# Graph propagation with a layer norm: row sums through transposes, later rows summed flat, a wider ring of split buffers

## The chip, the cores and the metric

The kernel runs on one core of a Trainium2 chip. The metric is the device time of one execution in microseconds (us); lower is better. Five engines run their own instruction queues and meet at semaphores: TensorE (PE: matmuls and transposes into PSUM, the accumulator memory), VectorE (DVE), ScalarE (ACT), GpSimd (POOL) and SyncE (SP), which here issues every DMA. On-chip tensors lie in SBUF with 128 partitions.

## The reference

With `x` of 8192 x 128, `adj` of 8192 x 8192 and one scalar `lambda_`, all float32:

```python
lambda_max = 1.0 + relu(lambda_)
alpha, beta = (2.0 * lambda_max - 2.0) / lambda_max, 2.0 / lambda_max
Ak = alpha * I + beta * adj
d = where(isinf(Ak.sum(axis=1) ** -0.5), 0.0, Ak.sum(axis=1) ** -0.5)
out = layernorm(x + d[:, None] * (Ak @ (d[:, None] * x)))
```

The matrix is 256 MB. Every row's sum is needed before any product with that row's `x` can be made, because the columns are scaled by the same `d`.

## The kernel before

**Blocks.** `adj` is cut into 16 x 16 blocks of 512 x 512 (1 MB each); block (r, c) holds the rows of panel r and the columns of panel c. A load brings one block into one of 17 slots (`slot0` to `slot16`, L412). **Products.** Block (r, c) times `y` of panel c is accumulated for panel r (`product`, L438). A block is four 128 x 512 quarters, two to a half. A plain half is float32 (L457, two matmuls shown for each quarter). A split half is cheaper on TensorE: ScalarE rounds the half into a buffer `hi` (L727), VectorE writes the rest in place as `slot_r` (L548), and TensorE makes three reduced-precision passes for each quarter with `y_hi` and `y_lo` (L469, L471, L473). In this text a product has no, one or two split halves; "half-split" means one of the two. There are four `hi` buffers (`HI_BUFS`): ScalarE may write one again when TensorE has multiplied the half that used it.

**Panels and banks.** Products of rows 12 to 15 stay in PSUM (`resident`); those of rows 0 to 11 go through three banks `prod` and are added to `acc` by VectorE (`gather`, L554). Column 0 of each 128-wide piece of `y` is one, so row 0 of the product of a block (r, c) with c < r also carries that block's row sums; only the blocks with c >= r have to be summed apart, and they are the "ups" of row r.

**Steps.** Step t (0 to 15) multiplies blocks with `y` of panel t, and meanwhile sums the ups of row t + 1, from which `y` of panel t + 1 is made. An up is either **held** (VectorE sums it, L538 to L542, and its slot keeps it until its product, so it is loaded once) or **flat** (ScalarE sums a second copy laid out by rows, L734, the slot comes free at once, and the block is loaded again for its product). `choose` (L143) holds up to 12 blocks at a time. When the ups are done VectorE folds the partial sums (`fold`, L561), TensorE sums them over partitions with four matmuls against a column of ones (`row_sums`, L477), VectorE scales (`scale`), GpSimd takes the power, and VectorE makes `y`, `y_hi` and `y_lo` (`ready`). The last step, 15, also takes the blocks that were left over; after the last block of a panel its sum is transposed (`turn`, L483), VectorE adds `x` and takes the layer norm's statistics (L615 to L624), GpSimd makes the scales, ScalarE normalises (L751), and SP stores.

**Order.** `Step.arrange` writes one list of ups and products for each step, and every engine walks it; VectorE is kept two items behind with its gathers (`LAG`). `split_quota` decides how many halves of a step are split. `place` gives each load, in the order of use, the free slot whose last user ends first; SP issues the loads in that order, and each waits until the last user of its slot is done (L405 to L412). In step 14 five slots are set aside for the end.

Of the kernel before, what the change touches and what calls it, by code (L numbers as in the profile page):

```python
# [32 lines left out]
LOAD_US = 2.49  # L33

# [25 lines left out]
class Item:  # L60


    def __init__(self, r, blocks):
        self.r, self.blocks = r, blocks
        self.g = self.bank = self.resident = None


class Step:


    def __init__(self, t, np_, kept, places):
# [55 lines left out]
class Plan:  # L127
# [13 lines left out]
    def choose(self, np_):  # L141
# [3 lines left out]
        for d in range(np_):  # L145
            for r in range(np_ - d):
                span = range(r, r + d + 1)
                if d < BAND or all(load[s] < HELD_MAX for s in span):
                    held.add((r, r + d))
                    for s in span:  # L150
                        load[s] += 1
        return held

    def split_quota(self, st):
# [6 lines left out]
        vector = 0.6 * gathers + 2.4 * len(st.sums) + (6.0 if st.ups else 2.7 * self.np_)  # L161
        tensor = 3.41 * products + (2 if st.ups else 0.64 * self.np_)
        even = int((tensor - vector) / 1.557)
        if st.t < self.np_ // 2:
            even = min(even, int((tensor - LOAD_US * loads + 6) / 0.427))
        return max(0, min(2 * products, even))

    def number(self):
# [4 lines left out]
        self.gathers = []  # L173
        pos = 0
        for st in self.steps:
            quota = self.split_quota(st)
            forced = [b for x in st.items for b in x.blocks if b.c < st.t]
            free = sum(len(x.blocks) for x in st.items) - len(forced)
            quota, done = max(0, min(quota - 2 * len(forced), 2 * free)), 0
            for kind, e in st.order:  # L180
# [10 lines left out]
                elif kind == "mul":  # L191
                    if e.r >= self.np_ - RESIDENT:
                        e.resident = e.r - (self.np_ - RESIDENT)
                    else:
                        e.g = len(self.gathers)
                        self.gathers.append(e)
                        e.bank = e.g % BANKS
                    for b in e.blocks:
                        b.m = len(self.products)
                        self.products.append(b)  # L200
                        if b.c < st.t:
# [4 lines left out]
                        for h in range(2 - split, 2):  # L206
                            b.halves.append((h, len(self.halves)))
                            self.halves.append(2 * b.m + h + 1)
                        if split:
# [7 lines left out]
                        if b.c == b.r - 1:  # L217
                            self.last_lower[b.r] = e
        final = self.steps[-1]
        rotating = [x for x in final.items if x.g is not None]  # L220
        self.first_final = rotating[0].g
        for i, x in enumerate(rotating):
            x.bank = i % 2

    def bank_free(self, x):

        if x.g >= self.first_final:
            return max(self.first_final, x.g - 1)
        return x.g - (BANKS - 1)

    def place(self):
# [3 lines left out]
        self.epi = None  # L235
# [36 lines left out]
def gnn_resnorm(nc, x, adj, flat, lam, out):  # L272
# [6 lines left out]
    PARTS = max((p[1] + 1 for r, n in flat_of.items() for j in range(n) for p in flat_parts(j, n)), default=1)  # L279
    sums_to = {st.t + 1: sum(len(v.sums) for v in plan.steps if v.t <= st.t) for st in plan.steps}  # L280
# [10 lines left out]
    with ExitStack() as ctx:  # L291
# [16 lines left out]
        ones = sb("ones", [P, 1])  # L308
# [9 lines left out]
        flat_all = sb("flat_all", [P, K])  # L318
        base = sb("base", [P, K])
        d_all = sb("d_all", [P, NP * K])  # L320
        d_sq = sb("d_sq", [P, NP * K])
# [31 lines left out]
        y_ready = sem("y_ready")  # L353
        hi_ready = sem("hi_ready")
# [22 lines left out]

        def panel(r):
# [5 lines left out]
        def turned(e):  # L384
            return row_ps[:, :] if e % 2 else prod[:, 2 * 512:3 * 512]

        def wait_load(eng, b):
            eng.wait_ge(slot_loaded[b.slot], 16 * b.round)

# [9 lines left out]
        def _(sp):  # L399
# [14 lines left out]
            def load_own(e, x):  # L414
                before = plan.epi_before[e // K]
                if before.m is not None:
                    sp.wait_ge(multiplied, 2 * before.m + 2)
                else:
                    sp.wait_ge(summed, before.sum_no + 1)
# [23 lines left out]
        def _(pe):  # L443
            def product(x, b):
# [3 lines left out]
                pe.wait_ge(y_ready, b.c + 1)  # L448
# [13 lines left out]
                for h, n in b.halves:  # L462
                    pe.wait_ge(lo_ready, n + 1)
                    for j in range(2):
# [3 lines left out]
                        hi_k = hi[:, n % HI_BUFS, j * W:(j + 1) * W]  # L468
# [8 lines left out]
            def row_sums(r):  # L477
                pe.wait_ge(folded, r + 1)
                for k in range(K):
                    mm = pe.matmul(row_ps[:, k:k + 1], part[:, k:W:K], ones[:, :], start=True, stop=True)  # L480
                mm.then_inc(row_summed, 1)

            def turn(e):  # L483
# [5 lines left out]
                if e == 0:  # L489
                    pe.wait_ge(ident_set, 1)  # L490
# [24 lines left out]
        def _(dve):  # L515
# [8 lines left out]
            link(nc.vector.memset(ones[:, :], 1.0))  # L524
# [19 lines left out]
            def split_lo(b):  # L544
                for h, n in b.halves:
# [3 lines left out]
                                            hi[:, n % HI_BUFS, :].bitcast(F32), ALU.subtract).then_inc(lo_ready, 1)  # L549

            def gather(x):
                if x.resident is None:
                    dve.wait_ge(multiplied, 2 * x.blocks[-1].m + 2)
# [6 lines left out]

            def fold(r):  # L561
# [4 lines left out]
                dve.wait_ge(summed, sums_to[r])  # L566
                ins = nc.vector.tensor_tensor(part[:, :W], part[:, :W], part[:, W:], ALU.add)  # L567
                if r >= 1:
                    link(ins)
                    x = plan.last_lower[r]  # L570
                    if x.resident is None:
                        gather_to(x.g + 1)
                        dve.wait_ge(gathered, x.g + 1)
                        lower = panel(r)
                    else:
                        dve.wait_ge(multiplied, 2 * x.blocks[-1].m + 2)
                        lower = bank(x)
                    ins = nc.vector.tensor_tensor(part[0:1, :W], part[0:1, :W], lower[0:1, :], ALU.add)
                ins.then_inc(folded, 1)

            def scale(r):
                dve.wait_ge(row_summed, r + 1)
                if flat_of[r]:
                    link(nc.vector.scalar_tensor_tensor(rs[:, 0, :], row_ps[:, 0:K], beta, base[:, :],
                                                        ALU.mult, ALU.add))
# [213 lines left out]
```

## Time and profile before

| | us |
|---|---|
| median of three runs (991.74 to 994.9) | 991.91 |
| the profiled execution | 991.68 |
| span of its trace | 989.9 |
| TensorE busy | 852.6 |
| VectorE busy | 647.4 |
| ScalarE busy | 443.6 |

The span is what the trace covers, from the first instruction to the last; 1.8 us of the profiled execution lie around it. Matmuls are pipelined and their ends are modelled, so what one costs TensorE is read from the starts of neighbours, not from its own duration. A landmark of each step is its `row_sums`: those of row 8 start at 531.9 us, of row 9 at 582.1, of row 10 at 633.8, of row 11 at 685.1, and the last product of step 14 ends at 842.9.

### The profile page before, as it was taken

What the parts mean: (1) busy time and instruction counts of PE and PEld (TensorE: products, weight loads), DVE (VectorE), ACT (ScalarE), POOL (GpSimd) and SP (SyncE); (2) the same over time, 40 slices, a digit from 0 to 9 for tenths busy, and PEclk for the clock granted to TensorE, in tenths of its full rate; (3) what the DMA queues carried; (4) which work ended last, traced back from release to release, by engine and by line L of the source; (5) the groups of instructions that cost most, each with busy time, mean ns of one, the idle gap of its engine ahead of it and who ended that gap; (6) DMA issues with size and microseconds to landing.
All of it is one profiled execution on the core that took longest, in us unless ns stands there. A gap on an engine that the chain in (4) does not pass through costs nothing.

```text
span 989.9 us, 8187 instructions
## 1 busy us (share of the span) xinstructions
PE 852.6 (86%) x2760; PEld 519.8 (53%) x2760; DVE 647.4 (65%) x915; ACT 443.6 (45%) x521; POOL 121.8 (12%) x124
## 2 busy tenths in 40 slices
PE   0087797897997989998998999999999989989995
PEld 0032342343453555565665666656656667567773
DVE  0411521413325777978878798897778877798995
ACT  6442043051341827465464645343322445467773
POOL 3000000000000000000000000000000000963442
PEclk9999999999999999999999999999999999999998
DMA  8999999999999999999999999897978829957961
GB/s 362 420 420 420 419 420 419 420 419 421 403 421 419 394 422 404 421 381 420 370 415 356 393 376 377 318 355 268 354 285 308 335 110 387 405 218 313 356 261 42
DMA packets 54328, 357.05 MB, mean 361 GB/s; under 512 B 6160, under 2 KB 6160, under 8 KB 12304
## 3 DMA queue, kind: packets, MB, share of 16 engines
q1 hardware_dynamic: 54288, 356.54, 90.2%
q8 instruction: 22, 0.36, 0.1%
q14 instruction: 18, 0.15, 0.0%
HBM read 352.32 MB, written 4.19 MB: 360 GB/s over the span
## 4 chain that ended last, share of the span: by engine, by line
PE 53%; DMA 24%; DVE 15%; issue 3%; ACT 3%; SPq 1%; POOL 0%; ACTq 0%; POOLq 0%; DVEq 0%
DMA slot<-adj_dram 19%; PE prod L457 16%; PE resident L457 9%; PE prod L469 7%; PE prod L471 6%; PE prod L473 6%; DMA slot<-flat_dram 5%; DVE slot_r L548 5%; DVE part L542 3%; DVE part L541 3%; PE row_ps L480 3%; PE resident L469 2%; PE resident L471 2%; PE resident L473 2%; ACT slot L734 1%
## 5 line engine op out<-in xcount | busy, mean ns | idle before, releaser
L727 ACT ACTIVATE hi<-slot 128x1024 fp32r<-128x1024 f32 x260 | 270.5, 1055 | 311.4 <-DMA slot<-adj_dram 151.3
L548 DVE TENSOR_TENSOR slot_r<-slot,hi 128x1024 fp32r<-128x1024 f32 x260 | 317.3, 1245 | 74.1 <-ACT hi L727 73.3
L457 PE MATMUL prod<-slot,y 128*128 128x512 f32 x720 | 331.4, 598 | 32.1 <-DMA slot<-adj_dram 27.6
L734 ACT ACTIVATE slot<-slot 128x2048 f32<-128x2048 f32 (+3 forms) x96 | 141.8, 1478 | 198.7 <-DMA slot<-flat_dram 198.4
L457 PEld LDWEIGHTS prod<-slot,y 128*128 128x128 f32 x720 | 134.8, 191 | 177.3 <-issue 167.9
L469 PE MATMUL prod<-hi,y_hi 128*128 128x512 f32 x408 | 196.8, 482 | 14.9 <-DVE slot_r L548 14.6
L554 DVE TENSOR_TENSOR acc<-acc,prod 128x512 f32<-128x512 f32 x167 | 113.5, 682 | 98.9 <-PE prod L457 89.6
L471 PE MATMUL prod<-slot_r,y_hi 128*128 128x512 f32 x408 | 160.9, 394 | 0.0
L473 PE MATMUL prod<-hi,y_lo 128*128 128x512 f32 x408 | 160.0, 392 | 0.0
L457 PE MATMUL resident<-slot,y 128*128 128x512 f32 x288 | 133.7, 598 | 14.8 <-DMA slot<-adj_dram 14.8
L469 PEld LDWEIGHTS prod<-hi,y_hi 128*128 128x128 f32 x408 | 77.2, 189 | 59.7 <-issue 34.3
L471 PEld LDWEIGHTS prod<-slot_r,y_hi 128*128 128x128 f32 x408 | 77.1, 189 | 31.7 <-issue 19.1
L457 PEld LDWEIGHTS resident<-slot,y 128*128 128x128 f32 x288 | 52.9, 190 | 69.5 <-issue 67.0
L473 PEld LDWEIGHTS prod<-hi,y_lo 128*128 128x128 f32 x408 | 77.0, 189 | 18.7
L541 DVE TENSOR_TENSOR part<-part,slot 128x1024 f32<-128x1024 f32 x48 | 59.2, 1234 | 40.1 <-DMA slot<-adj_dram 39.6
L692 POOL TENSOR_TENSOR rs<-rs,neg_half 128x4 f32<-128x4 f32 x16 | 16.1, 1009 | 521.4 <-DVE rs L589 521.4
L469 PE MATMUL resident<-hi,y_hi 128*128 128x512 f32 x112 | 57.9, 517 | 15.3 <-DVE slot_r L548 15.3
L480 PE MATMUL row_ps<-ones,part 128*128 128x1 f32 x128 | 29.0, 348 | 48.7 <-DVE part L567 48.7
L542 DVE TENSOR_TENSOR part<-part,slot 128x1024 f32<-128x1024 f32 x48 | 58.8, 1225 | 1.6
L538 DVE TENSOR_TENSOR part<-slot 128x1024 f32<-128x1024 f32 x16 | 20.5, 1279 | 58.4 <-DMA slot<-adj_dram 58.3
L480 PEld LDWEIGHTS row_ps<-ones,part 128*128 128x128 f32 x128 | 31.4, 325 | 50.5 <-DVE part L567 48.7
L687 POOL TENSOR_TENSOR xin<-xin 128x508 f32<-128x508 f32 x16 | 20.7, 1296 | 260.7 <-DMA xin<-x_dram 260.6
(61 smaller groups left out, 415.4 us busy)
## 6 DMA issues: line engine op xcount, KB each, us to landing
slot<-adj_dram SPq DMA_DIRECT2D x256, 1024.0 KB, 10.7
slot<-flat_dram SPq DMA_DIRECT2D x72, 1024.0 KB, 12.6
xin<-x_dram SPq DMA_DIRECT2D x16, 256.0 KB, 5.2
slot<-x_dram SPq DMA_DIRECT2D x16, 256.0 KB, 6.5
out_dram<-slot SPq DMA_DIRECT2D x16, 256.0 KB, 8.8
lam_sb<-lam_dram SPq DMA_DIRECT2D x1, 0.5 KB, 3.0
```

The source lines that it names most:

```text
L457: mm = pe.matmul(bank(x), y[:, p, k * D:(k + 1) * D], slots[b.slot][:, k * W:(k + 1) * W], start=(begins and done == 1), stop=(last and do ...
L469: pe.matmul(bank(x), y_hi[:, q, cols], hi_k, start=(begins and done == 1), stop=False, skip_group_check=x.resident is not None)
L471: pe.matmul(bank(x), y_hi[:, q, cols], slots_r[b.slot][:, k * W:(k + 1) * W], start=False, stop=False, skip_group_check=x.resident is not ...
L473: mm = pe.matmul(bank(x), y_lo[:, q, cols], hi_k, start=False, stop=(last and done == K), skip_group_check=x.resident is not None)
L480: mm = pe.matmul(row_ps[:, k:k + 1], part[:, k:W:K], ones[:, :], start=True, stop=True)
L541: link(nc.vector.tensor_tensor(part[:, :], part[:, :], src[:, :HALF], ALU.add))
L542: nc.vector.tensor_tensor(part[:, :], part[:, :], src[:, HALF:], ALU.add).then_inc(summed, 1)
L548: nc.vector.tensor_tensor(slots_r[b.slot][:, cols], slots[b.slot][:, cols], hi[:, n % HI_BUFS, :].bitcast(F32), ALU.subtract).then_inc(lo_ ...
L554: nc.vector.tensor_tensor(panel(x.r), panel(x.r), bank(x), ALU.add).then_inc(gathered, 1)
L687: nc.gpsimd.tensor_tensor(v[:, :, 1:], v[:, :, 1:], v[:, :, 0:1].to_broadcast([P, K, D - 1]), ALU.subtract).then_inc(x_centred, 1)
L727: nc.scalar.activation(hi[:, n % HI_BUFS, :], slots[b.slot][:, h * HALF:(h + 1) * HALF], ACT.Copy).then_inc(hi_ready, 1)
L734: ins = nc.scalar.activation(part_of, part_of, ACT.Copy, accum_out=flat_sum[:, b.r, k, j:j + 1])
```

## The change

1. **Row sums (all rows).** The four matmuls with ones become four transposes of `part` into `row_ps`, followed by a sum over 128 columns on VectorE (`row_all`). 2. **Rows 11 to 15 flat.** `choose` holds no up of a row from 11 on; for these rows ScalarE sums all ups, nothing is folded, VectorE copies row 0 of the last lower product (`low_row`), and the four transposes are of one partition. 3. **Split quota.** Its constants are new, so halves move between steps. In the last step the leftovers of rows 10 to 15 now come first. 4. **Eight hi buffers.** From the first split half of step 11 on, two slots serve as four more `hi` buffers. `place` takes them out of the rotation at the first load of a block that step 11 or a later one multiplies; that is block (8, 11), held, loaded in step 7. 5. **`y_parts`.** Plain halves wait for `y` alone, split halves for `y_hi` and `y_lo`.

What the plan then holds (loads are 1 MB each; before / after):

| step | products | split halves | sums held | sums flat | loads |
|---|---|---|---|---|---|
| -1 to 6 | 112 / 112 | 65 / 55 | 36 / 36 | 64 / 64 | 188 / 188 |
| 7 | 16 / 16 | 21 / 21 | 4 / 4 | 4 / 4 | 20 / 20 |
| 8 | 16 / 16 | 21 / 21 | 4 / 4 | 3 / 3 | 19 / 19 |
| 9 | 16 / 16 | 20 / 19 | 5 / 5 | 1 / 1 | 17 / 17 |
| 10 | 16 / 16 | 20 / 28 | 5 / 0 | 0 / 5 | 16 / 16 |
| 11 to 14 | 39 / 30 | 49 / 45 | 10 / 0 | 0 / 10 | 32 / 33 |
| 15 | 41 / 50 | 64 / 90 | 0 / 0 | 0 / 0 | 36 / 50 |
| all | 256 / 256 | 260 / 279 | 64 / 49 | 72 / 87 | 328 / 343 |

```diff
@@ Step @@
+        if row == np_:
+            again.sort(key=lambda x: (x.r < np_ - RESIDENT - 2, x.r))
...
@@ Plan.choose @@
-            for r in range(np_ - d):
+            for r in range(min(np_ - d, FLAT_FROM)):
...
@@ Plan.split_quota @@
-        vector = 0.6 * gathers + 2.4 * len(st.sums) + (6.0 if st.ups else 2.7 * self.np_)
-        tensor = 3.41 * products + (2 if st.ups else 0.64 * self.np_)
-        even = int((tensor - vector) / 1.557)
+        vector = 0.6 * gathers + 2.44 * len(st.sums) + (6.2 if st.ups else 2.4 * self.np_)
+        tensor = 3.41 * products + (1 if st.ups else 0.64 * self.np_)
+        even = int((0.97 * tensor - vector) / 1.43)
...
@@ Plan @@
+    def hi_buf(self, n):
+
+        return n % HI_BUFS if n < self.wide_half else (n - self.wide_half) % (HI_BUFS + 2 * WIDE_SLOTS)
...
+        wide = {b for st in self.steps if st.t >= WIDE_FROM for x in st.items for b in x.blocks}
...
+            if self.wide is None and b in wide:
+                self.wide = sorted(free, key=freed)[:WIDE_SLOTS]
+                self.wide_before = [last[s] for s in self.wide]
+                free -= set(self.wide)
...
@@ TensorE @@
+                n = P if held_sums[r] else 1
                 for k in range(K):
-                    mm = pe.matmul(row_ps[:, k:k + 1], part[:, k:W:K], ones[:, :], start=True, stop=True)
+                    mm = pe.transpose(row_ps[:, k * P:k * P + n], part[:n, k:W:K], ident[:n, :n])
                 mm.then_inc(row_summed, 1)
...
-                pe.wait_ge(y_ready, b.c + 1)
+                if len(b.halves) < 2:
+                    pe.wait_ge(y_ready, b.c + 1)
...
                 for h, n in b.halves:
+                    pe.wait_ge(y_parts, b.c - SPLIT_FROM + 1)
                     pe.wait_ge(lo_ready, n + 1)
...
@@ VectorE @@
+                if held_sums[r]:
+                    link(nc.vector.tensor_reduce(row_all[:, :], by_k(row_ps[:, :]), AXIS.X, ALU.add))
+                    row = row_all[:, :]
+                else:
+                    row = row_ps[:, 0:W:P]
...
@@ ScalarE @@
-                    if n >= HI_BUFS:
-                        act.wait_ge(multiplied, plan.halves[n - HI_BUFS])
-                    nc.scalar.activation(hi[:, n % HI_BUFS, :], slots[b.slot][:, h * HALF:(h + 1) * HALF],
+                    if plan.hi_user[n] is not None:
+                        act.wait_ge(multiplied, plan.halves[plan.hi_user[n]])
+                    elif plan.hi_buf(n) >= HI_BUFS:
+                        slot_free(act, plan.wide_before[(plan.hi_buf(n) - HI_BUFS) // 2])
+                    nc.scalar.activation(hi_part(n), slots[b.slot][:, h * HALF:(h + 1) * HALF],
                                          ACT.Copy).then_inc(hi_ready, 1)
```

SP's loads in step 8, for the products of rows 13, 14, 15, 0, 1 and 2, before:

```order
L412 DMA slot8<-adj_dram 128x2048
L412 DMA slot11<-adj_dram 128x2048
L412 DMA slot5<-adj_dram 128x2048
L412 DMA slot16<-adj_dram 128x2048
L412 DMA slot12<-adj_dram 128x2048
L412 DMA slot8<-adj_dram 128x2048
```

And the first five of the same products with the change:

```order
L452 DMA slot9<-adj_dram 128x2048
L452 DMA slot16<-adj_dram 128x2048
L452 DMA slot8<-adj_dram 128x2048
L452 DMA slot9<-adj_dram 128x2048
L452 DMA slot16<-adj_dram 128x2048
```

A slot came round every five loads and now comes round every three: 12 slots are held here, and two more are out of the rotation.

VectorE in step 11, where the sums of row 12 end, before (`part<-part,slot` is a sum of a held block, L567 and L578 are the fold):

```order
L554 TENSOR_TENSOR acc<-acc,prod 128x512
L541 TENSOR_TENSOR part<-part,slot 128x1024
L542 TENSOR_TENSOR part<-part,slot 128x1024
L567 TENSOR_TENSOR part<-part 128x512
L578 TENSOR_TENSOR part<-part,resident 1x512
```

The same place with the change:

```order
L587 TENSOR_TENSOR slot_r<-slot,hi 128x1024
L595 TENSOR_TENSOR acc<-acc,prod 128x512
L621 TENSOR_REDUCE flat_all<-flat_sum 128x4
L622 TENSOR_SCALAR base<-flat_all,coef 128x4
L616 COPY part<-resident 1x512
L587 TENSOR_TENSOR slot_r<-slot,slot_r 128x1024 x2
```

The sums of held blocks and the fold are gone; a small reduction of ScalarE's sums and the copy of one partition stand there, and `slot_r<-slot,slot_r` is a split half whose hi buffer lies in a slot.

## Rows read from the trace of the kernel before

**Rows 1.** Windows: stretch, us, busy (count) by engine, TensorE clock, DMA share, GB/s.

```profile
0.00:531.90 531.90, 424.20 (x1198) 227.91 (x1198) 267.35 (x339) 220.74 (x254) 27.19 (x29) 0.99 1.00 410
531.90:582.10 50.20, 47.72 (x167) 31.27 (x167) 41.72 (x50) 26.51 (x32) 2.81 (x2) 1.00 0.95 375
582.10:633.80 51.70, 50.20 (x179) 33.60 (x179) 46.04 (x54) 24.65 (x29) 2.30 (x2) 1.00 0.93 358
633.80:685.10 51.30, 48.73 (x169) 32.55 (x167) 44.02 (x49) 20.15 (x20) 2.04 (x2) 0.97 0.84 307
685.10:842.90 157.80, 152.15 (x535) 100.90 (x533) 125.01 (x155) 61.13 (x59) 10.09 (x10) 1.00 0.80 297
842.90:989.90 147.00, 129.58 (x522) 93.53 (x520) 123.28 (x270) 90.47 (x130) 77.37 (x80) 0.97 0.67 264
```

**Rows 2.** Timeline of TensorE, steps 10 and 12: start, us, operation, count.

```profile
710.84 3.60 PE L457 MATMUL resident<-slot,y 128*128 128x512 f32 x8
714.27 1.88 PE L457 MATMUL prod<-slot,y 128*128 128x512 f32 x4
...
717.37 1.88 PE L457 MATMUL prod<-slot,y 128*128 128x512 f32 x4
...
764.49 0.40 PE L469 MATMUL prod<-hi,y_hi 128*128 128x512 f32 x1
...
767.26 0.40 PE L469 MATMUL prod<-hi,y_hi 128*128 128x512 f32 x1
```

**Rows 3.** Timeline of TensorE, row sums of row 10 and a turn.

```profile
633.67 1.80 PE L480 MATMUL row_ps<-ones,part 128*128 128x1 f32 x8
635.33 1.96 PE L457 MATMUL resident<-slot,y 128*128 128x512 f32 x4
...
853.71 0.64 PE L495 MATMUL prod<-ident,acc 128*128 128x128 f32 x4
854.18 1.88 PE L457 MATMUL resident<-slot,y 128*128 128x512 f32 x4
```

**Rows 4.** Groups of instructions by shape: count, busy us, mean ns, idle before.

```profile
L541 DVE TENSOR_TENSOR part<-part,slot 128x1024 f32<-128x1024 f32 x48 | 59.2, 1234 | 40.1 <-DMA slot<-adj_dram 39.6
L727 ACT ACTIVATE hi<-slot 128x1024 fp32r<-128x1024 f32 x260 | 270.5, 1055 | 311.4 <-DMA slot<-adj_dram 151.3 <-PE prod L473 110.9 <-PE resident L473 48.3
L734 ACT ACTIVATE slot<-slot 128x2048 f32<-128x2048 f32 x50 | 95.5, 1909 | 174.9 <-DMA slot<-flat_dram 174.8
```

**Rows 5.** Chain of waits, start of step 14: start, us, what.

```profile
804.79 4.79 DMA slot<-adj_dram
```

**Rows 6.** Timeline of TensorE, the same place: idle before and its releaser in brackets.

```profile
809.72 1.96 PE L457 MATMUL resident<-slot,y 128*128 128x512 f32 x4 [2.18 <-DMA slot<-adj_dram]
812.47 0.50 PE L469 MATMUL resident<-hi,y_hi 128*128 128x512 f32 x1 [0.80 <-DVE slot_r L548]
```

**Rows 7.** DMA issues in 480 to 640 us: count, KB, median us to landing.

```profile
slot<-adj_dram SPq DMA_DIRECT2D x47, 1024.0 KB, 7.4
```

**Rows 8.** The same in 640 to 700 us.

```profile
slot<-adj_dram SPq DMA_DIRECT2D x18, 1024.0 KB, 4.8
```

**Rows 9.** Timeline of ScalarE in step 8: a flat sum waits for its block.

```profile
550.61 1.06 ACT L734 ACTIVATE slot<-slot 128x1024 f32<-128x1024 f32 x1 [2.25 <-DMA slot<-flat_dram]
```

**Rows 10.** VectorE's line 548: min/median/max ns; 885 to 970 us, then 842.9 to 865 us.

```profile
L548 DVE TENSOR_TENSOR slot_r<-slot,hi x48: 1190/1220/1228, 887.0 to 969.0; 128x1024 fp32r<-128x1024 f32 x48
...
L548 DVE TENSOR_TENSOR slot_r<-slot,hi x6: 1704/2041/2104, 843.8 to 861.4; 128x1024 fp32r<-128x1024 f32 x6
```

**Rows 11.** Timeline of GpSimd at the start of the last step.

```profile
842.45 21.91 POOL L698 TENSOR_TENSOR slot<-slot,own 128x512 f32<-128x512 f32 x16 [15.58 <-DVEq L649]
```

**Rows 12.** Timeline of VectorE in the last step: statistics, then four split halves.

```profile
913.01 1.12 DVE L615 SCALAR_TENSOR_TENSOR slot<-prod,nbr,slot 128x127 f32<-128x127 f32 x4
...
915.36 4.60 DVE L548 TENSOR_TENSOR slot_r<-slot,hi 128x1024 fp32r<-128x1024 f32 x4
919.88 0.68 DVE L554 TENSOR_TENSOR acc<-acc,prod 128x512 f32<-128x512 f32 x1
```

More of the change, by code:

```diff
@@ L195, in number @@
                         e.g = len(self.gathers)
+                        e.before = next((v.g for v in reversed(self.gathers) if v.r == e.r), None)
                         self.gathers.append(e)
@@ L218, in number @@
                             self.last_lower[b.r] = e
+        self.wide_half = next(n for n, v in enumerate(self.half_step) if v >= WIDE_FROM)
+        last = {}
+        self.hi_user = []
+        for n in range(len(self.halves)):
+            self.hi_user.append(last.get(self.hi_buf(n)))
+            last[self.hi_buf(n)] = n
         final = self.steps[-1]
@@ L279, in gnn_resnorm @@
     PARTS = max((p[1] + 1 for r, n in flat_of.items() for j in range(n) for p in flat_parts(j, n)), default=1)
+    held_sums = {st.t + 1: len(st.sums) for st in plan.steps}
     sums_to = {st.t + 1: sum(len(v.sums) for v in plan.steps if v.t <= st.t) for st in plan.steps}
@@ L414, in load_own @@
             def load_own(e, x):
[L415 to L419, printed above, removed]
+                slot_free(sp, plan.epi_before[e // K])
                 sp.dma_start(own_x(e), x_rows[x.r * P:(x.r + 1) * P, :]).then_inc(xe_loaded[e], 16)
@@ L559, in gather_to, with low_row @@
                     gather_count[0] += 1
+            def low_row(r):
+                x = plan.last_lower[r]
+                if x.resident is None:
+                    gather_to(x.g + 1)
+                    dve.wait_ge(gathered, x.g + 1)
+                    lower = panel(r)
+                else:
+                    dve.wait_ge(multiplied, 2 * x.blocks[-1].m + 2)
+                    lower = bank(x)
+                if held_sums[r]:
+                    dve.wait_ge(summed, sums_to[r])
+                    return nc.vector.tensor_tensor(part[0:1, :W], part[0:1, :W], lower[0:1, :], ALU.add)
+                dve.wait_ge(row_summed, r)
+                return nc.vector.tensor_copy(part[0:1, :W], lower[0:1, :])
             def fold(r):
@@ L565, in fold @@
                     nc.vector.tensor_scalar(base[:, :], flat_all[:, :], beta, alpha, ALU.mult, ALU.add)
[L566 to L578, printed above, removed]
+                if held_sums[r]:
+                    dve.wait_ge(summed, sums_to[r])
+                    ins = nc.vector.tensor_tensor(part[:, :W], part[:, :W], part[:, W:], ALU.add)
+                    if r >= 1:
+                        link(ins)
+                        ins = low_row(r)
+                else:
+                    ins = low_row(r)
                 ins.then_inc(folded, 1)
@@ L738, in stage @@
                 if x.resident == 0:
[L739 to L743 removed]
+                    slot_free(act, plan.epi_before[K])
                 act.wait_ge(multiplied, 2 * x.blocks[-1].m + 2)
@@ L771, in _ @@
             for f, end in ends.items():
+                if end + 1 >= len(final_blocks) and final_items[f].resident is not None:
+                    stage(final_items[f])
                 if end + NORM_LAG >= len(final_blocks):
```

76 lines of the change are left out of this document (45 added, 31 removed).

## The prediction

> **What bounds the kernel now.** Read the windows first [rows 1]: the span cut at landmarks, with each engine's busy time and the DMA share. Up to 531.9 us the DMA engines are full (share 1.00, 410 GB/s). The 208 loads of steps -1 to 7 are 218 MB, which at that rate are the 531.9 us: the queue sets the time, and no engine does. Between 531.9 and 685.1 the share falls from 0.95 to 0.84 while TensorE is busy for nearly all of it; from 685.1 on TensorE alone is near full (152.15 of 157.8, 129.58 of 147.0), and VectorE stands close behind it in the last stretch (123.28).
>
> Since matmuls overlap, TensorE's prices are read from starts [rows 2]: a plain product takes 714.27 - 710.84 = 3.43 us, a half-split one 3.10, a fully split one 2.77, so a split half saves 0.33. Row sums take 1.66 and a turn of four transposes 0.47 [rows 3]. With these I add up TensorE's work in each stretch; the rest of the stretch is lost in waits. Counts come from the plan's lists.
>
> **The change part by part.**
>
> *To 531.9 us: nothing.* Steps -1 to 7 have the same 208 loads. Row sums shorter by 1.19 us and ten split halves fewer lie under the queue. If the queue weren't the limit, eight row sums would give 9.5 us; I take 0, plus or minus 2.
>
> *531.9 to 685.1 (153.2 us): loses 12.8.* Both kernels have 46 products here and three row sums. Before: 46 x 3.43 - 59 x 0.33 + 3 x 1.66 = 143.3, so 9.9 are lost. After: 46 x 3.43 - 62 x 0.33 + 3 x 0.47 = 138.7, if the new transposes cost what a turn costs. But 12 of the 17 slots are held, and the two slots for hi buffers leave the rotation in step 7, four steps before they are used: five slots turn round before, three after. A load can start only when the product that used its slot has ended. The nearest row for a late load is the start of step 14 before, where one was issued with one product to go: it landed 4.79 us after the release [rows 5], TensorE stood still for 2.18 and 0.80 [rows 6], and lone loads take 4.8 in the median [rows 8]. With three slots, the second half of a step gives each load two products, 6.2 us. That covers 4.8. A split half is ready after 4.8 + 1.06 (ScalarE [rows 4]) + 1.22 (VectorE [rows 10]) = 7.1 us; a half-split product needs it only after its plain half, at 7.9, and doesn't wait, a fully split one waits 0.9, or 0.3 to 0.4 where the row sums or a plain stretch lie between. There are seven of these in steps 7 to 9: 4.7 us.
>
> At a step's start two loads fall to each product. Step 8: the load for its first product has one product to go (2.8, and 0.9 of the wait just counted), so TensorE waits 1.1, and 0.6 for the split half. The next flat block is issued when step 7 ends and lands 4.8 later; ScalarE takes about 2.3 for a flat block (1.91 in one piece [rows 4]; most come in two, and 2.3 is my estimate), in order, ahead of the rounding of the next held product: 3.1 more. A flat block already kept ScalarE waiting there with five slots [rows 9]. The next two products wait 0.4 and 1.7. Sum 6.9. Step 9, with one flat block, and sums of 2.5 us on VectorE [rows 4] in ScalarE's place: 1.1 + 0.6 + 0.8 + 0.8 + 1.0 = 4.3. Step 10, with five flat blocks and fully split products: 1.1 + 0.6 + 4.9 + 1.7 + 1.8 + 1.3 = 11.4. Total 4.7 + 22.6 = 27.3; the stretch becomes 166.0. I let these waits take the place of the 9.9 lost before, because both are TensorE waiting for a block or its split half. Bounds: -4.6 (138.7 + 9.9, if short leads cost nothing) to +36 (below).
>
> The page "DMA: Bandwidth & Descriptors" of the Trainium skill, section "Anatomy of one DMA — SWDGE (gpsimd) path", fits 2.0 us plus bytes over 436 GB/s, which would be 4.4 us for a 1 MB load, for another queue than this one. By it each of some 13 waits would be 0.4 shorter and the stretch would lose 8 instead of 12.8; the measured 4.8 is used.
>
> *685.1 to 842.9 (157.8 us): gains 41.2.* Rows 12 to 15 have no held sums, so no held blocks come due: 47 products become 38, with 59 split halves in both; nine products move to the last step. Before: 161.2 - 19.5 + 6.6 = 148.3, lost 9.5. After: 130.3 - 19.5 + 0.8 = 111.6; four transposes of one partition aren't in the trace, and lie between 0 and a turn's 0.47, so 0.2 each. Held slots come free, so loads lead by 17 us and more and the 3.0 of rows 6 goes; ten sums leave VectorE, and 10 flat blocks of about 2.3 come to ScalarE, busy for 61.13 of 157.8 [rows 1]. I take 5 lost: 116.6. Bounds of the loss, 0 and 12: gains of 46 and 34.
>
> *842.9 to 989.9 (147 us): loses 22.3.* TensorE before: 41 x 3.43 - 64 x 0.33 + 16 x 0.47 = 127.0; 20 are waits and the tail after the last product. After: 50 x 3.43 - 90 x 0.33 + 7.5 = 149.3, plus the same 20: 169.3. Cover for it: VectorE gets 26 more halves at 1.13 (four in 919.88 - 915.36 [rows 12]); 90 x 1.13 + 16 x 2.35 (statistics of a panel, 915.36 - 913.01) + 12 gathers of 0.6 = 146.5, just under TensorE. DMA: 50 loads at 2.5 us are 125, covered. Eight hi buffers let ScalarE run further ahead; before, that wait cost VectorE little, so 0. Bounds: 18 to 40.
>
> *At nothing:* `y_parts` frees plain halves earlier by the two instructions that make `y_hi` and `y_lo`, but TensorE still has two to five products of the old step to do there; without these the gain would be about 1 a step. The reduction over 512 columns, 0.6 if a pass over 1024 takes 1.22 [rows 10], sits on VectorE beside TensorE's products; if it were on the path in all eleven rows that have it, it would cost 7.
>
> **Sum:** 0 + 12.8 - 41.2 + 22.3 = -6.1. The span goes from 989.9 to 983.8; 1.8 us lie around it in the profiled execution (991.68), so 985.6. The median of the runs, 991.91, is 0.2 above that execution.
>
> **Rivals.**
>
> A. *Short leads cost nothing*: waits at one load lengthen the lead of the next ones, and the ring settles. Then the second stretch gains 4.6: 968. For it: 6.2 against 4.8 us. Against: rows 6, where exactly this cost 3.0. 0.22.
>
> B. *The ring of three starves the queue, slower than before.* If loads land as in 480 to 640 us (7.4 [rows 7]) instead of 4.8, three products take 7.4 + 3.1 = 10.5 instead of 9.3, which over some 20 products is 8, and six late loads at the step starts cost 2.6 more each, 16: +24, 1009. It decides from a landing time of 5.8 us, where the sum passes 994.9. Against it: 7.4 comes from loads that queue behind others, and here fewer are under way. 0.12.
>
> C. *VectorE sets the last step.* While GpSimd multiplies for 21.91 us [rows 11], a split half on VectorE takes 2.04 instead of 1.22 [rows 10]. Before there were six; if VectorE has no slack, 11 fit into that time and cost 9: 155.5 against TensorE's 149.3, and the end comes 6 later, 992. The page "SBUF — State Buffer", section "SBUF: two separate sides", of the Trainium skill speaks of an exclusive lock for the whole instruction; by that VectorE would lose up to all 21.9 us, 168.4 in all, and the time would be 1005. The rows show a slowing by two thirds and not a stop. 0.13.
>
> D. *The flat rows do not shorten steps 11 to 14*, since ScalarE sums five to one flat blocks in order ahead of its rounding: at 2.3 x 10 on the path the third stretch gains 18 only, 1009. 0.03.
>
> **How the numbers follow.** The sum has 0.50; within its bounds (976 to 996) 0.32 lies below 988.9, 0.10 within 0.3% of 991.9 (988.9 to 994.9, about what a measurement tells from no change) and 0.08 above. A adds 0.22 to faster. B adds 0.01 to same and 0.11 to slower, C 0.03, 0.05 and 0.05, D 0.01 to same and 0.02 to slower. Faster 0.57, same 0.17, slower 0.26. The range runs from 964, which takes in most of A, to 1000; it leaves out B, D and the edges of A and C, some 0.19.
>
> **What would show it.** Row sums 9, 10 and 11 some 54, 55 and 57 us apart; TensorE waiting for `slot<-adj_dram` and `slot_r` at the starts of steps 8, 9 and 10, most of all under the second flat block of step 10; the DMA share below 0.9 there; 117 us from row 11's sums to the last product of step 14; then 169 to the end, with VectorE and TensorE both near full. The prediction is wrong if the row sums of rows 8 to 11 keep their old distance (A), if TensorE waits for nearly every load in steps 7 to 9 (B), or if VectorE is without gaps while TensorE waits for it in the last step (C).

## The result, and the profile after

| | before | after |
|---|---|---|
| median of 20 runs each, same chip, us | 992.72 | 995.99 |
| range, us | 990.89 to 998.16 | 993.75 to 999.93 |
| span of the profiled execution, us | 989.9 | 996.6 |

The ratio is 1.0029, with a 95% interval of 1.0018 to 1.0039: the changed kernel is a little slower, where 0.6% faster was forecast. The range, 964 to 1000, held the time.

The windows of the changed kernel, cut at the same landmarks as [rows 1] (row sums of rows 8, 9, 10 and 11, and the last product of step 14); columns are the window, its length, each engine's busy time with its count, the granted clock of TensorE, the DMA share and the rate:

```profile
core 0: us, PE busy (x) PEld busy (x) DVE busy (x) ACT busy (x) POOL busy (x), PEclk, DMA share, GB/s
0.00:526.50 526.50, 419.09 (x1144) 213.32 (x1145) 262.46 (x336) 209.66 (x243) 25.03 (x29) 0.99 1.00 411
526.50:586.90 60.40, 50.51 (x163) 31.90 (x162) 41.51 (x50) 24.98 (x31) 2.04 (x2) 0.94 0.85 316
586.90:645.40 58.50, 50.93 (x173) 31.55 (x172) 47.02 (x55) 22.71 (x28) 2.04 (x2) 1.00 0.82 306
645.40:701.60 56.20, 47.55 (x171) 32.18 (x170) 38.28 (x47) 35.18 (x41) 2.04 (x2) 0.94 0.87 336
701.60:821.20 119.60, 116.97 (x443) 80.94 (x442) 100.26 (x136) 83.44 (x99) 12.49 (x9) 1.00 1.01 411
821.20:996.60 175.40, 156.28 (x645) 116.75 (x644) 158.16 (x300) 111.25 (x152) 86.25 (x80) 0.97 0.75 292
```

Set against before and the prediction, in us:

| stretch | before | predicted change | after | change | miss |
|---|---|---|---|---|---|
| to row sums 8 | 531.9 | 0 | 526.5 | -5.4 | -5.4 |
| row sums 8 to 11 | 153.2 | +12.8 | 175.1 | +21.9 | +9.1 |
| row sums 11 to last product of step 14 | 157.8 | -41.2 | 119.6 | -38.2 | +3.0 |
| last step | 147.0 | +22.3 | 175.4 | +28.4 | +6.1 |
| span | 989.9 | -6.1 | 996.6 | +6.7 | +12.8 |

The medians are 3.3 us apart, the spans 6.7: the profiled execution of the changed kernel took 998.41 us, 2.4 over its median, the one before 991.68, 1.0 under its own. So some 3.4 us of the misses can be spread between executions. The row sums of the kernel before start 0.1 to 0.2 us ahead of the marks of [rows 1], at 531.7, 581.9, 633.7 and 684.9; the table keeps the marks, and no change in it moves by more than 0.3 with the exact starts.

The gain of the third stretch came nearly whole. The second and the last stretch paid back more than was counted. In the second, TensorE waits for split halves (waits of TensorE, 526.5 to 701.6: what waited for what, us in all, times, longest):

```profile
PE prod L507 <- DVE slot_r L587: 22.8, 13, 5.7
PE resident L507 <- DVE slot_r L587: 2.2, 4, 1.2
PE prod L494 <- DMA slot<-adj_dram: 0.6, 1, 0.6
PE resident L494 <- DMA slot<-adj_dram: 0.4, 1, 0.4
```

VectorE is named, but VectorE is idle too. ScalarE's timeline in step 8 shows where it starts: a flat block comes late and is summed ahead of the next rounding (L784), VectorE's `slot_r` waits 7.32 for that, and TensorE 4.55:

```profile
548.33 1.06 ACT L784 ACTIVATE hi<-slot 128x1024 fp32r<-128x1024 f32 x1 [0.29 <-DMA slot<-adj_dram]
555.40 1.06 ACT L791 ACTIVATE slot<-slot 128x1024 f32<-128x1024 f32 x1 [6.01 <-DMA slot<-flat_dram]
...
557.50 1.04 ACT L784 ACTIVATE hi<-slot 128x1024 fp32r<-128x1024 f32 x1
```

```profile
558.57 1.22 DVE L587 TENSOR_TENSOR slot_r<-slot,hi 128x1024 fp32r<-128x1024 f32 x1 [7.32 <-ACT hi L784]
```

```profile
559.94 0.77 PE L507 MATMUL prod<-hi,y_hi 128*128 128x512 f32 x1 [4.55 <-DVE slot_r L587]
560.50 0.63 PE L509 MATMUL prod<-slot_r,y_hi 128*128 128x512 f32 x1
560.93 0.63 PE L511 MATMUL prod<-hi,y_lo 128*128 128x512 f32 x1
...
679.24 0.76 PE L507 MATMUL prod<-hi,y_hi 128*128 128x512 f32 x1 [5.66 <-DVE slot_r L587]
679.80 0.63 PE L509 MATMUL prod<-slot_r,y_hi 128*128 128x512 f32 x1
680.23 0.63 PE L511 MATMUL prod<-hi,y_lo 128*128 128x512 f32 x1
```

The block came late because its load was issued late. SP waited for a slot until TensorE had multiplied the half in it, and issued this load at 550.61, 7.37 us after the load before it:

```profile
550.18 0.39 PE L511 MATMUL prod<-hi,y_lo 128*128 128x512 f32 x1
```

```profile
543.24 0.33 SPq L452 DMA_DIRECT2D slot<-adj_dram  x1
550.61 0.80 SPq L452 DMA_DIRECT2D slot<-flat_dram  x2
```

The longest wait, 5.66 in step 10, has the same chain. Followed back one by one, the 17 waits for split halves (25.0 us) come from flat blocks on ScalarE in three cases (10.8), from a late load of the half itself in eight (8.9), and from sums of held blocks, a fold or their loads on VectorE in six (5.4).

Behind the two longest waits, the matmuls start 0.43 us apart, not 0.23: TensorE comes back at the lower of its two clocks (1.2 GHz instead of 2.4; the granted clock is 0.50 from 560.00 to 563.20 and from 676.00 to 682.70), which is why two windows show a granted clock of 0.94. The pause of 2.79 us before 546.00 ends in the same way.

### The profile page after: what moved, and what is told of

It is laid out like the page before. It is cut to its first block, busy times and chain, and to the rows that moved or that the text cites. A ratio compares the mean times of both kernels' runs of the same rounds, so it can differ in the third digit from the quotient of the medians.

```text
span 996.6 us, 8579 instructions
## 1 busy us (share of the span) xinstructions
PE 841.3 (84%) x2734; PEld 506.6 (51%) x2734; DVE 647.7 (65%) x921; ACT 487.2 (49%) x592; POOL 129.9 (13%) x124
## 4 chain that ended last, share of the span: by engine, by line
PE 46%; DMA 31%; DVE 14%; ACT 4%; issue 3%; SPq 1%; POOL 0%; ACTq 0%; DVEq 0%; POOLq 0%
DMA slot<-adj_dram 25%; PE prod L494 13%; DVE slot_r L587 7%; PE prod L507 7%; PE prod L509 7%; PE prod L511 7%; DMA slot<-flat_dram 6%; PE resident L494 5%; PE resident L507 2%; ACT slot L791 2%; PE resident L511 2%; PE resident L509 2%; ACT hi L784 2%; DVE part L580 1%; DVE part L581 1%
## 5 line engine op out<-in xcount | busy, mean ns | idle before, releaser
L494 PE MATMUL prod<-slot,y 128*128 128x512 f32 x676 | 310.8, 600 | 35.2 <-DMA slot<-adj_dram 28.7
L784 ACT ACTIVATE hi<-slot 128x1024 fp32r<-128x1024 f32 x212 | 217.2, 1052 | 194.7 <-DMA slot<-adj_dram 147.3
L587 DVE TENSOR_TENSOR slot_r<-slot,hi 128x1024 fp32r<-128x1024 f32 x212 | 259.8, 1250 | 78.7 <-ACT hi L784 78.1
L791 ACT ACTIVATE slot<-slot 128x2048 f32<-128x2048 f32 (+3 forms) x122 | 172.3, 1413 | 237.3 <-DMA slot<-flat_dram 237.3
L507 PE MATMUL prod<-hi,y_hi 128*128 128x512 f32 x322 | 152.4, 473 | 29.3 <-DVE slot_r L587 29.0
L511 PE MATMUL prod<-hi,y_lo 128*128 128x512 f32 x322 | 127.6, 396 | 0.0
L587 DVE TENSOR_TENSOR slot_r<-slot,slot_r 128x1024 fp32r<-128x1024 f32 x67 | 85.5, 1305 | 5.4 <-ACT slot_r L784 5.3
L784 ACT ACTIVATE slot_r<-slot 128x1024 fp32r<-128x1024 f32 x67 | 68.7, 1052 | 34.7 <-PE prod L511 16.6
L580 DVE TENSOR_TENSOR part<-part,slot 128x1024 f32<-128x1024 f32 x38 | 47.2, 1243 | 34.2 <-DMA slot<-adj_dram 33.9
L509 PE MATMUL resident<-slot_r,y_hi 128*128 128x512 f32 x128 | 52.1, 407 | 0.0
```

The source lines that it names most:

```text
L494: mm = pe.matmul(bank(x), y[:, p, k * D:(k + 1) * D], slots[b.slot][:, k * W:(k + 1) * W], start=(begins and done == 1), stop=(last and do ...
L507: pe.matmul(bank(x), y_hi[:, q, cols], hi_k, start=(begins and done == 1), stop=False, skip_group_check=x.resident is not None)
L509: pe.matmul(bank(x), y_hi[:, q, cols], slots_r[b.slot][:, k * W:(k + 1) * W], start=False, stop=False, skip_group_check=x.resident is not ...
L511: mm = pe.matmul(bank(x), y_lo[:, q, cols], hi_k, start=False, stop=(last and done == K), skip_group_check=x.resident is not None)
L580: link(nc.vector.tensor_tensor(part[:, :], part[:, :], src[:, :HALF], ALU.add))
L587: nc.vector.tensor_tensor(slots_r[b.slot][:, cols], slots[b.slot][:, cols], hi_part(n, F32), ALU.subtract).then_inc(lo_ready, 1)
```

## The experiments

Two theories stood at the start. **R**: the ring of three slots costs the second stretch. **Q**: the other edits do it (the new row sums, the quotas, flat blocks on ScalarE). For the last step, **V**: GpSimd's multiplications slow VectorE's split halves and TensorE waits. Where the landmarks fell in the profiled execution of each kernel, in us from the start: the start of the row sums of rows 3, 8 to 11 and 15, then the end of the last product of step 14 (where it is used), then the span:

| kernel | row 3 | 8 | 9 | 10 | 11 | 15 | step 14 ends | span |
|---|---|---|---|---|---|---|---|---|
| before | 256.5 | 531.7 | 581.9 | 633.7 | 684.9 | 823.3 | 842.9 | 989.9 |
| after | 256.4 | 526.5 | 586.9 | 645.5 | 701.7 | 815.0 | 821.2 | 996.6 |
| late reservation | 256.4 | 527.3 | 576.8 | 626.2 | 674.1 | 787.4 | 793.7 | 968.9 |
| four hi buffers, no slot taken | 256.3 | 526.6 | 575.9 | 625.4 | 673.3 | 787.1 | | 969.2 |
| ring of four | 256.4 | 526.6 | 579.5 | 632.2 | 683.2 | 797.0 | | 978.5 |
| before, two slots idle | 256.3 | 532.8 | 590.9 | 654.1 | 717.7 | 866.0 | | 1032.7 |
| before, new row sums | 256.6 | 526.8 | 575.9 | 625.8 | 675.1 | 807.3 | | 973.5 |
| no flat rows, four hi buffers | 256.6 | 527.5 | 577.4 | 626.8 | 675.4 | 808.6 | | 973.4 |
| own features on ScalarE, slots not moved | 256.4 | 527.4 | 576.6 | 626.2 | 675.0 | 788.3 | 794.6 | 964.8 |
| late reservation, 32 bytes of padding | 252.3 | 519.7 | 570.3 | 620.5 | 670.7 | 784.5 | | 965.9 |

### The ring

Late reservation, the changed kernel with one condition more:

```diff
-            if self.wide is None and b in wide:
+            if self.wide is None and b in wide and b.sum_no is None:
```

> The changed kernel, but its two slots for hi buffers leave the rotation at the first load for a product of step 11, not at the load of held block (8,11) in step 7; all else as it was. Theory R (the ring of three instead of five slots costs the second stretch, and the row sums of row 8 came 5.4 us early only because two blocks fewer had been loaded by then): row sums of row 8 near 531, rows 8 to 11 some 150 us apart instead of 175, the rest as in the changed kernel, so 976 to 981 us. Rival Q (the new row sums, the split quotas and the flat blocks on ScalarE cost the second stretch, not the ring): rows 8 to 11 stay 170 us or more apart, 993 to 998 us.

972.57 us, 0.978 of before (0.975 to 0.981), and so, by the two ratios, 24 us faster than the changed kernel. Its windows from row sums 8 to 11:

```profile
527.30:576.80 49.50, 46.51 (x164) 29.94 (x163) 42.32 (x51) 26.65 (x32) 3.10 (x2) 1.00 0.97 381
576.80:626.20 49.40, 49.12 (x174) 31.97 (x173) 45.72 (x54) 23.39 (x28) 2.83 (x2) 1.00 0.97 371
626.20:674.10 47.90, 45.29 (x172) 31.12 (x170) 37.47 (x46) 33.29 (x39) 2.04 (x2) 1.00 0.95 377
```

146.8 us against 175.1, the clock back at 1.00, the DMA share at 0.95 to 0.97. TensorE's waits in this stretch:

```profile
PE prod L507 <- DVE slot_r L587: 3.4, 4, 1.0
PE resident L507 <- DVE slot_r L587: 2.5, 3, 1.9
```

That is 5.9 us, where the changed kernel has 26.0. R holds and Q falls. One part of R's expectation fell too: the row sums of row 8 stay at 527.3 with the whole ring, so the 5.4 us of the first stretch were no mere lack of loaded blocks.

Four hi buffers, no slot taken at all (`WIDE_SLOTS = 0`):

> The changed kernel with no slot taken for hi buffers at all: four hi buffers to the end, and the ring of slots stays whole. Theory R: the second stretch is that of the kernel with the late reservation (about 150 us). What eight buffers are worth from step 11 is the difference of the two kernels: 0 to 3 us by the prediction, which put it at nothing; 976 to 984 us. If ScalarE's longer lead over VectorE matters in the last step, it is 5 us or more behind the late reservation.

973.57 us, 0.979 (0.975 to 0.983). The four further buffers, for which the ring was cut, are worth nothing that can be measured.

The ring cut alone, in the kernel before; the slots come back unused at step 11:

```diff
+            if self.idle is None and b in wide:
+                self.idle = sorted(free, key=freed)[:2]
+                free -= set(self.idle)
+            if self.idle and b in wide and b.sum_no is None:
+                free |= set(self.idle)
+                self.idle = []
             s = min(free, key=freed)
```

> The kernel before, but two slots leave the rotation at the load of held block (8,11) in step 7 and come back, unused, at the first load for a product of step 11. Theory R: the ring alone costs 15 to 20 us, 1007 to 1012 us, with TensorE waiting for blocks and split halves in steps 7 to 10. Rival Q: 992 to 995 us.

1028.76 us, 1.035 (1.031 to 1.039): 33 us, more than expected. In the profiled execution, the slowest of the four, the loss is 32.8 us at row sums 11 and 41.0 at row sums 12; here step 10 still holds five sums and runs on three slots to its end, which may be where the last 8 come from. Why the stretch to row sums 11 loses more than 15 to 20 is open. Waits of TensorE from 532 to 768 us:

```profile
PE prod L476 <- DVE slot_r L555: 27.8, 20, 4.2
PE prod L464 <- DMA slot<-adj_dram: 3.1, 3, 1.4
PE resident L476 <- DVE slot_r L555: 2.9, 3, 1.8
PE resident L464 <- DMA slot<-adj_dram: 1.2, 2, 0.9
```

One slot instead of two taken early (`WIDE_SLOTS = 1`):

> The changed kernel, its early reservation in step 7 as it was, but of one slot instead of two (six hi buffers): a ring of four from step 7. The lead of a load in steps 7 to 9 is then three products, 9.3 us, against the 7.1 us after which a split half is ready, and two instead of one product at a step's start. By the prediction's way of counting only the step starts still wait, some 4 us in all: 975 to 979 us. If the ring costs in proportion to the slots taken (some 27 us in the trace for two): 984 to 988 us.

980.26 us, 0.988 (0.986 to 0.990). Row sums 8 to 11 take 156.5 us, 9.7 more than with the whole ring, where two slots cost 28.3. The time lies between the two expectations: in this stretch the second slot costs 18.6, twice the first.

### The row sums alone

The kernel before with edit 1 and nothing else:

```diff
-                    mm = pe.matmul(row_ps[:, k:k + 1], part[:, k:W:K], ones[:, :], start=True, stop=True)
+                    mm = pe.transpose(row_ps[:, k * P:(k + 1) * P], part[:, k:W:K], ident[:, :])
...
+                link(nc.vector.tensor_reduce(row_all[:, :], by_k(row_ps[:, :]), AXIS.X, ALU.add))
```

> The kernel before with the row sums by four transposes and a VectorE reduction, and nothing else. The prediction's step: nothing up to the row sums of row 8, then 1.2 us for each of the row sums 8 to 15 less up to 0.6 where the reduction lies on the path: 5 to 9 us faster, 983 to 988 us. Rival: the reduction and its wait take back what TensorE gains, 990 to 993 us.

977.58 us, 0.983 (0.979 to 0.987): 18 us, twice what was expected. Of the 16.4 in the span, 4.9 come before the row sums of row 8, where the queue was said to set the time. This stretch of the kernel before, then of this one (from row sums 3 to row sums 8):

```profile
256.50:531.70 275.20, 252.61 (x806) 153.18 (x805) 194.56 (x234) 137.52 (x153) 12.89 (x10) 0.99 0.99 407
```

```profile
256.60:526.80 270.20, 247.69 (x785) 146.17 (x784) 199.12 (x239) 136.79 (x152) 11.55 (x10) 0.99 1.01 415
```

The same loads, a DMA share near 1.00 both times, but 407 and 415 GB/s. Up to row 3 the queue does set the time (256.5 and 256.6: three shorter row sums gained nothing); from there it had room. The five row sums 3 to 7 saved 5.0 us, the seven from 8 to 14 another 11.1 (291.6 to 280.5 between row sums 8 and 15). That is 1.0 and 1.6 each, where the pace counts 1.2 (1.66 to 0.47 us); these rows do not show what makes the difference.

### The flat rows and the rest

Rows 11 to 15 held as before, four hi buffers, all other edits kept (`FLAT_FROM = 16`, `WIDE_SLOTS = 0`):

> The changed kernel with four hi buffers and no reserved slots, and with rows 11 to 14 held as in the kernel before: row sums by transposes, y signalled apart, the new split quotas and the sorted last step stay. The prediction gave the flat rows 11 to 14 some 13 us net of the row sums (nine products moved to a step where they are covered): by it 984 to 988 us. The two runs with late reservation and with the row sums alone are 5 us apart, with these four edits between them: by that 975 to 980 us.

975.71 us, 0.983 (0.981 to 0.985). That is the ratio of the new row sums alone, so `y_parts`, the quotas and the order of the last step together add nothing that can be measured. The flat rows bring 2 to 4 us, and the intervals of the ratios overlap: the kernel with four hi buffers is at 0.979 (0.975 to 0.983), and by spans row sums 11 to the end take 298.0 here and 295.9 there. The prediction's 13 did not come.

### The last step

The own features scaled on ScalarE, panel by panel, on top of the late reservation (ScalarE does four `activation` with `scale=own`, GpSimd's loop is gone). The first such kernel had a new tile for its zero bias, which moved the slots by 32 bytes; the second keeps the zero in an old tile:

```diff
-            for e in range(NP):
-                scale_own(e)
...
+                for k in range(K):
+                    ins = nc.scalar.activation(z[:, k * D:(k + 1) * D], z[:, k * D:(k + 1) * D], ACT.Identity,
+                                               bias=zero, scale=own[:, r * K + k:r * K + k + 1])
+                ins.then_inc(own_scaled, 1)
```

> The kernel with the late reservation, but the own features of each panel are scaled on ScalarE, panel by panel in the last step, and GpSimd multiplies nothing. Theory V (in the last step GpSimd's 27.8 us beside VectorE make 13 split halves cost 2.05 instead of 1.22 us, and TensorE waits for them): no half above 1.3 us at the start of the last step, the waits of 0.35 and the one of 2.33 us go, the last step takes 167 to 170 us instead of 175, 965 to 968 us. Rival (the last step is as long as TensorE's work and its start; VectorE catches up anyway): 971 to 974 us.

> The kernel with the own features scaled on ScalarE, with its zero column inside a tile that was there already, so that the slots start at byte 88032 as in the changed kernel. What is left is the last step without GpSimd's multiplications beside VectorE. Theory V: 420 GB/s at the start, the last step 170 us as before with 175 in the kernel with the late reservation, 966 to 969 us. Rival (the whole gain of that kernel came from the DMA rate): 971 to 974 us.

960.49 us, 0.968 (0.966 to 0.970), the fastest of all; without the shift 966.44, 0.974 (0.971 to 0.977). VectorE's split halves in the first 27.3 us of the last step, by form (count, busy us, mean ns, idle before), first with the late reservation, then with GpSimd's work gone:

```profile
L587 DVE TENSOR_TENSOR slot_r<-slot,slot_r 128x1024 fp32r<-128x1024 f32 x7 | 13.5, 1975 | 0.0
L587 DVE TENSOR_TENSOR slot_r<-slot,hi 128x1024 fp32r<-128x1024 f32 x5 | 9.5, 1938 | 0.0
```

```profile
L587 DVE TENSOR_TENSOR slot_r<-slot,slot_r 128x1024 fp32r<-128x1024 f32 x8 | 9.5, 1213 | 0.1
L587 DVE TENSOR_TENSOR slot_r<-slot,hi 128x1024 fp32r<-128x1024 f32 x8 | 9.4, 1216 | 0.0
```

That is 16 halves instead of 12 in the same time, and the windows of the two show what TensorE made of it: 25.15 us busy instead of 21.40, clock 0.94 instead of 0.87.

```profile
793.70:821.00 27.30, 21.40 (x72) 14.53 (x72) 26.98 (x31) 12.13 (x13) 26.52 (x16) 0.87 0.71 287
```

```profile
794.60:821.90 27.30, 25.15 (x99) 18.50 (x99) 25.89 (x48) 22.60 (x33) 4.34 (x4) 0.94 0.79 322
```

The last step takes 170.2 us instead of 175.2. V holds. The two kernels with moved slots, this change in one of them, bear it out: 960.49 us (959.39 to 961.17) against 966.20 (963.70 to 967.72, the padding below). TensorE's waits for `slot_r` are gone from these 27.3 us, but over the whole step they fall from 6.4 to 4.4 only, less than the 5.0 gained; the low clock behind the wait of 2.33 us is gone too, and the rest these rows do not divide. A pause of 2.15 us at the start of the step remains in both, for which the profile shows no releaser.

Fewer split halves in the last step of the kernel with late reservation, 70 instead of 90:

```diff
-        return max(0, min(2 * products, even))
+        return max(0, min(2 * products, even if st.ups else 70))
```

> The kernel with the late reservation, but 70 instead of 90 split halves in the last step. VectorE gets 20 x 1.13 = 22.6 us less, TensorE 20 x 0.33 = 6.6 us more. If VectorE sets the last step throughout: 5 to 8 us faster, 965 to 968 us. If TensorE sets it and only the slow halves at the start cost something: 2 to 6 us slower, 974 to 979 us. Theory V expects the second, since 34 products at the start must be fully split either way.

969.42 us, 0.977 (0.974 to 0.980), against 0.978: no difference, so neither expectation. VectorE's waits in the last step tell why:

```profile
DVE slot L670 <- PE prod L535: 12.6, 5, 4.5
DVE slot L670 <- PE row_ps L535: 8.7, 5, 2.5
```

With 90 halves these two are 2.4 and 1.8: VectorE and TensorE were level. With 70, VectorE waits for TensorE's turns. TensorE's own waits for `slot_r` fall from 6.4 us to 1.2, which about pays for the 6.6 us of work that it has more.

### Where the slots start

The padding, one unused tile of 32 bytes per partition, in the kernel with late reservation and in the kernel before:

```diff
         nmean = sb("nmean", [P, K])
+        pad = sb("pad", [P, 8])
```

> The kernel with the late reservation and one unused tile of 32 bytes per partition ahead of the slots, nothing else. Slot 0 moves from byte 88032 of a partition to byte 88064, a multiple of 64, and the other slots with it. The kernel that scaled the own features on ScalarE had the same shift by a new tile, and its first 250 us ran at 427 instead of 420 GB/s. Theory S (the start of the slots sets the DMA rate): 427 GB/s here too, row sums of row 3 near 252 instead of 256.4, 965 to 968 us. Rival (the rate came from something else in that kernel): 420 GB/s and 971 to 974 us.

> The kernel before and one unused tile of 32 bytes per partition ahead of the slots, nothing else: slot 0 moves from byte 88288 (32 above a multiple of 64) to 88320 (a multiple of 64). Theory S: 427 GB/s up to the row sums of row 3, these near 252 instead of 256.5, and 4 to 7 us faster in all, 985 to 989 us. Rival: 420 GB/s, no change.

966.20 us, 0.972 (0.969 to 0.975), against 0.978 without; and 986.74 us, 0.994 (0.992 to 0.996), for the kernel before. The windows up to row sums 3, with late reservation, without and with the padding:

```profile
0.00:256.40 256.40, 169.80 (x381) 70.51 (x382) 74.81 (x107) 83.02 (x101) 14.27 (x19) 1.00 1.00 414
```

```profile
0.00:252.30 252.30, 168.29 (x380) 70.06 (x381) 74.75 (x107) 83.03 (x101) 14.28 (x19) 1.00 1.00 421
```

From 60 to 250 us, past the start, the rate is 420 and 427 GB/s. The share is 1.00 both times. S holds in both kernels: where the slots start sets the rate. Which multiple it takes, these four starts do not tell, since 88064 and 88320 are multiples of 256 as well as of 64. The shift also makes up the 6 us between the two kernels with ScalarE's scaling.

## Why the prediction was wrong

**The first stretch, 0 expected, -5.4 measured.** The step that failed is "the queue sets the time, and no engine does", read from a DMA share of 1.00. The queue does so to row 3 only; from there 407 GB/s rose to 415 when TensorE got faster. The eight row sums that I took at 0 gave 4.9 in the kernel that changes nothing else. The bound of plus or minus 2 did not hold.

**The second stretch, +12.8 expected, +21.9 measured.** The mechanism was right, and its price came out: the waits of the three-slot ring were counted as 27.3, and the difference to the kernel with the whole ring is 28.3. That the two agree so well is partly luck, as the pieces below show. What failed is the sentence "I let these waits take the place of the 9.9 lost before". They did not: with the whole ring the stretch takes 146.8 for 138.7 of work, so 8.1 are still lost, and the ring's waits come on top. 138.7 + 8.1 + 28.3 = 175.1. In detail they lie elsewhere than counted: 60, 58 and 56 us between the row sums, not 54, 55 and 57; step 8 was worst, not step 10. And the 28.3 are not all waits: 20.1 are (26.0 against 5.9); after three pauses of 2.79 us and more some eight matmuls start 0.2 us too far apart, 5 us in all, a price that I had left out; for the other 3 these rows name nothing. Rival A (short leads cost nothing) fell. Rival B's condition, landings above 5.8 us, did not come (4.9 in the median from 526 to 640 us); TensorE waited behind flat blocks, late loads and VectorE's sums, 19 times in the stretch, not for each load.

**The third stretch, -41.2 expected, -38.2 measured.** The 5 us of loss were 8.0 (119.6 less the 111.6 of work). Inside the bounds; it is 119.6 with the late reservation as well, so the ring has no part in it. Two of the 3.0 are a term that I had too small: four transposes of one partition, put at 0.2 and at most a turn's 0.47, hold TensorE for 0.56, and the stretch has five row sums (11 to 15), not four, so 2.8 instead of 0.8:

```profile
738.35 0.63 PE L521 MATMUL row_ps<-ident,part 1*128 1x1 f32 x4
738.91 1.13 PE L494 MATMUL resident<-slot,y 128*128 128x512 f32 x2
```

Rival D, a gain of 18 only, fell.

**The last step, +22.3 expected, +28.4 measured.** This is the contention of rival C, near its price: I gave it 11 slow halves and 6 us. 13 halves took 1.97 us in the mean while GpSimd multiplied, and the step is 170.2 with GpSimd's work gone (169.3 was forecast), 175.2 with it. VectorE does not set the step alone, as C had it: fewer halves do not shorten it. I had this as a rival of 0.13, on the ground that VectorE's 146.5 lies under TensorE's 149.3; that sum had no row for the halves that GpSimd slows, which rows 10 and 11 already priced. The Trainium skill, page "SBUF — State Buffer", section "SBUF: two separate sides", speaks of an exclusive lock for a whole instruction. The trace agrees, and I had misread [rows 10] and [rows 11] as a mere slowing of both. The two engines take turns, and a duration in the trace holds the wait for the other's instruction. In the changed kernel a multiplication takes 1.04 us when no half runs beside it and 2.02 when one does; a half takes 1.22 alone and 2.06 beside, and one of each ends every 2.0 us:

```profile
826.02 2.02 POOL L753 TENSOR_TENSOR slot<-slot,own 128x512 f32<-128x512 f32 x1
...
827.07 2.06 DVE L587 TENSOR_TENSOR slot_r<-slot,slot_r 128x1024 fp32r<-128x1024 f32 x1
...
841.88 1.04 POOL L753 TENSOR_TENSOR slot<-slot,own 128x512 f32<-128x512 f32 x1
...
842.87 1.04 POOL L753 TENSOR_TENSOR slot<-slot,own 128x512 f32<-128x512 f32 x1
843.29 1.70 DVE L587 TENSOR_TENSOR slot_r<-slot,slot_r 128x1024 fp32r<-128x1024 f32 x1
```

The last half starts at 843.29, while a multiplication runs to 843.91, and takes 0.5 longer than alone. So the 1.37 of [rows 11] (21.91 / 16) is a mixture of 1.04 and 2.02, and 1.74 here (27.80 / 16) another. The prediction's 1005 took the lock to stop VectorE for GpSimd's whole loop; it stops each half for one multiplication, some 0.8 us.

**At nothing**: right, as far as the runs can tell, for `y_parts` and the eight buffers; the reduction took nothing back that shows in the 18 us of the row sums.

So the sign was lost by two terms, 8 us of standing loss that I let the ring replace and 6 us of contention that I left to a rival; the 5.4 us of the first stretch gave back more than a third of both. The larger truth is that the change holds one good part (the row sums, 18 us), one small one (the flat rows, 2 to 4) and one that costs 24 to 28 and buys nothing (two slots taken four steps too early).

## What to carry to other kernels

When buffers are set aside for a later phase, look at which load triggers it: one early load of a held block can shrink a ring long before the new buffers are used. New waits add to the loss that a stretch already has unless a row shows that they cover the same time. A DMA share of 1.00 says that something is always under way, not that the rate is at its limit; compare the GB/s.

## What the runs showed of the hardware

- Slots that start at bytes 88064 and 88320 of a partition load at 427 GB/s, those that start at 88032 and 88288 at 420. The first two are multiples of 64 and of 256, the others 32 short of one. Both kernels gained 0.6% by it.
- GpSimd's multiplications of 128x512 in SBUF and VectorE's 128x1024 subtractions of two SBUF tiles take turns: 1.04 and 1.22 us alone, 2.02 and 2.06 beside each other. Beside VectorE's gathers from PSUM (0.68) and its statistics a multiplication keeps its 1.04.
- After pauses of 2.79, 4.55 and 5.66 us TensorE's matmuls start 0.43 us apart at first, after one of 1.95 (before 666.66 us) not. The length of the pause alone does not tell: in the kernel with a ring of four the clock falls after 1.91 us, in the fastest kernel (own features on ScalarE, slots moved) it stays after 2.91:

```profile
577.14 0.47 PE L507 MATMUL resident<-hi,y_hi 128*128 128x512 f32 x1 [1.91 <-DVE slot_r L587]
...
577.79 0.63 PE L511 MATMUL resident<-hi,y_lo 128*128 128x512 f32 x1
578.22 0.63 PE L507 MATMUL resident<-hi,y_hi 128*128 128x512 f32 x1
```

```profile
645.62 0.47 PE L508 MATMUL prod<-hi,y_hi 128*128 128x512 f32 x1 [2.91 <-DVE slot_r L588]
...
646.16 0.39 PE L512 MATMUL prod<-hi,y_lo 128*128 128x512 f32 x1
646.38 0.40 PE L508 MATMUL prod<-hi,y_hi 128*128 128x512 f32 x1
```

- Four 128x128 transposes of `part` take TensorE 0.47 us where the matmuls against one column took 1.66; four transposes of one partition take 0.56.
